# Adding the residual in the output transfer instead of on an engine

## The diff under test

SyncE stores resid (x + h + beta) into out, chunk by chunk, as soon as GpSimd has added beta to it. GpSimd, in place of its four adds, waits for the chunk's store and for its scaled rows, and issues a transfer that adds y_sb onto out in DRAM. VectorE's add of the last chunk is gone. SyncE waits for all five of these transfers at the end.

```diff
-        y_made = [sem(f"y_made{c}") for c in range(CHUNKS)]
-        out_stored = sem("out_stored")
+        resid_stored = [sem(f"resid_stored{c}") for c in range(CHUNKS)]
+        out_added = sem("out_added")
...
-                for c in ORDER:
-                    sp.wait_ge(y_made[c], 1)
-                    sp.dma_start(out_rows[c], y_sb[:, c * CHUNK:(c + 1) * CHUNK, :]).then_inc(out_stored, 16)
-                sp.wait_ge(out_stored, 16 * CHUNKS)
+
+                for n, c in enumerate(ORDER):
+                    sp.wait_ge(resid_made, n + 1)
+                    sp.dma_start(out_rows[c], resid[:, c * CHUNK:(c + 1) * CHUNK, :]).then_inc(resid_stored[c], 16)
+                for c in range(CHUNKS):
+                    sp.wait_ge(resid_stored[c], 16)
+                sp.wait_ge(out_added, 16 * CHUNKS)
...
-                pool.wait_ge(resid_made, CHUNKS)
-
-                for n, c in enumerate(ORDER[:-1]):
-                    y = y_sb[:, c * CHUNK:(c + 1) * CHUNK, :]
+
+                for n, c in enumerate(ORDER):
+                    pool.wait_ge(resid_stored[c], 16)
                     pool.wait_ge(y_scaled, n + 1)
-                    gp.tensor_tensor(y, y, resid[:, c * CHUNK:(c + 1) * CHUNK, :], ALU.add)\
-                        .then_inc(y_made[c], 1)
+                    gp.dma_start(out_rows[c], y_sb[:, c * CHUNK:(c + 1) * CHUNK, :], accum_op=ALU.add)\
+                        .then_inc(out_added, 16)
...
-                    if n == CHUNKS - 1:
-                        dve.wait_ge(y_scaled, CHUNKS)
-                        dve.wait_ge(resid_made, n + 1)
-                        v.tensor_tensor(tiles(y_sb, c), tiles(y_sb, c), tiles(resid, c), ALU.add)\
-                            .then_inc(y_made[c], 1)
```

## What the kernel has to compute

```python
h = jnp.maximum(_layernorm(x, axis=-1), 0.0)
u = par_u[0] * par_u[1] * (diag_u[:, None] * h[:nu] @ W_u) + h[:nu]      # nu = 2048
i = par_i[0] * par_i[1] * (diag_i[:, None] * h[nu:] @ W_i) + h[nu:]
e = jnp.concatenate([u, i], axis=0)
y = adj @ (adj.T @ e)
mu = jnp.mean(y, axis=-1, keepdims=True)
var = jnp.var(y, axis=-1, keepdims=True)
return x + (y - mu) * jax.lax.rsqrt(var + LN_EPS) * ln_gamma + ln_beta + h
```

## Where the time went without the edit

| | us |
|---|---|
| median of 3 runs | 384.38 (384.28 to 384.59) |
| the profiled execution | 384.35 |
| its span in the profile | 382.6 |
| TensorE matmul busy | 371.1 (97%) |
| VectorE busy | 273.9 (72%) |
| ScalarE busy | 210.3 (55%) |
| GpSimd busy | 153.7 (40%) |
| its granted TensorE clock, mean | 0.996 |

### Profiler output for the unedited kernel

One profiled execution on the slowest core, in us unless ns is written; L12 is line 12 of the kernel. 1 busy time (PEld: TensorE's weight loads), 2 busy tenths in 40 slices (PEclk: granted clock), 3 DMA queues, 4 the chain that ended last, 5 costly groups with the idle time before them and its releaser, 6 DMA issues.

```text
span 382.6 us, 9941 instructions
## 1 busy us (share of the span) xinstructions
PE 371.1 (97%) x4110; PEld 171.7 (45%) x4110; DVE 273.9 (72%) x269; ACT 210.3 (55%) x417; POOL 153.7 (40%) x159
## 2 busy tenths in 40 slices
PE   7899999999999999999999999999999999999992
PEld 7764545555545463334343333333343333635441
DVE  5997565998777676924992697299459928987436
ACT  4833655848546728118904960792288059573232
POOL 3894623615516326155014505160632236066005
PEclk9999999999999999999999999999999999999998
DMA  7999999999999999992999599979959995920003
GB/s 231 352 349 347 347 348 348 349 347 348 348 348 348 348 348 348 345 321 81 325 347 348 175 349 349 303 228 348 348 179 352 348 348 180 348 64 2 3 3 137
DMA packets 106080, 107.92 MB, mean 282 GB/s; under 512 B 2376, under 2 KB 104776, under 8 KB 106056
## 3 DMA queue, kind: packets, MB, share of 16 engines
q1 hardware_dynamic: 105760, 107.55, 88.0%
q10 hardware_dynamic: 296, 0.02, 0.1%
HBM read 106.25 MB, written 1.31 MB: 281 GB/s over the span
## 4 chain that ended last, share of the span: by engine, by line
PE 84%; SPq 10%; DMA 3%; DVE 2%; issue 0%; ACT 0%
PE banks L735 35%; PE banks L723 23%; PE banks L705 17%; SPq L248 9%; PE banks L747 9%; DMA a_in<-in_adj_dram 3%; DVE a_in L640 1%; PE banks L813 1%; SPq L240 1%; DVE var L632 0%; SPq L244 0%; SPq L243 0%; ACT a_in L472 0%; DVE a_in L644 0%; DVE a_in L627 0%
## 5 line engine op out<-in xcount | busy, mean ns | idle before, releaser
L555 DVE STREAM_TRANSPOSE at<-a_in 128x1024 f32<-128x1024 f32 x160 | 183.5, 1206 | 29.9 <-issue 23.4
L302 POOL TENSOR_TENSOR moved<-a_in,zero_sb 32x512 f32<-32x512 f32 x114 | 117.5, 1031 | 193.8 <-DMA a_in<-in_adj_dram 186.6
L735 PE MATMUL banks<-at,t_rep 32*64 32x512 f32 x2560 | 140.9, 589 | 0.3 <-DVE t_rep L575 0.3
L414 ACT COPY moved<-a_in 32x512 f32<-32x512 f32 x190 | 116.9, 615 | 23.5 <-DMA a_in<-in_adj_dram 19.0
L735 PEld LDWEIGHTS banks<-at,t_rep 32*64 32x64 f32 x2560 | 55.5, 132 | 84.4 <-issue 83.6
L705 PE MATMUL banks<-a_in,e_sb 128*64 128x256 f32 x800 | 88.7, 380 | 0.1
L723 PE MATMUL banks<-a_in,e_sb 128*64 128x512 f32 x400 | 87.0, 592 | 0.0
L426 ACT COPY tT_q<-tT_sb 32x256 f32<-32x256 f32 x160 | 64.5, 403 | 22.3 <-DVE tT_sb L568 18.9
L705 PEld LDWEIGHTS banks<-a_in,e_sb 128*64 128x64 f32 x800 | 56.4, 137 | 34.5 <-issue 6.2
L419 ACT COPY tT_hi<-banks 64x256 f32<-64x256 f32 x20 | 7.4, 369 | 99.1 <-PE banks L723 65.9
L723 PEld LDWEIGHTS banks<-a_in,e_sb 128*64 128x64 f32 x400 | 29.4, 137 | 56.8 <-issue 56.8
(11 more groups left out here) (54 smaller groups left out, 98.9 us busy)
## 6 DMA issues: line engine op xcount, KB each, us to landing
a_in<-in_adj_dram SPq DMA_DIRECT2D x100, 1024.0 KB, 10.1
resid<-in_x_dram SPq DMA_DIRECT2D x5, 256.0 KB, 4.0
out_dram<-a_in SPq DMA_DIRECT2D x5, 256.0 KB, 2.0
at<-in_L_gnn_W_u_dram SPq DMA_DIRECT2D x2, 16.0 KB, 3.8
at<-in_L_gnn_W_i_dram SPq DMA_DIRECT2D x2, 16.0 KB, 3.2
at<-in_L_gnn_par_u_dram ACTq DMA_DIRECT2D x1, 0.0 KB
at<-in_L_gnn_par_i_dram ACTq DMA_DIRECT2D x1, 0.0 KB
at<-in_L_gnn_diag_u_dram ACTq DMA_DIRECT2D x1, 8.0 KB, 4.1
```

The lines of the kernel that those rows point to most:

```text
L302: gp.tensor_tensor(dst, src, zero, ALU.subtract).then_inc(last_moved[b], 1)
L414: s.copy(dst, src).then_inc(last_moved[b], 1)
L555: v.transpose(dst, src).then_inc(turned[b][g], TURN // 2)
L735: ins = t.matmul(acc[h * D:(h + 1) * D, a, :], t_rep[a * Q:(a + 1) * Q, b, (k - a) % KQ, :], rows, start=(begin and k == 0), stop=(end and ...
```

## A guess before measuring

The prediction took the tail chain after the last matmuls over adj as the bound: from 378.92, 1.2 + 3.8 + 0.4 = 5.4 us instead of 3.7, 1.7 us longer, giving 386.1 us, range 384.2 to 389.2.

## Timing with the edit

The kernel now needs 0.84% more time.

The changed kernel takes 387.76 us (median, 387.35 to 388.19) where the kernel before takes 384.49 us: a ratio of 1.0084, 95% interval 1.0072 to 1.0096, so 3.3 us slower. The profiled execution took 387.53 us with a span of 385.7 us.

The account below looks back on a forecast made before the run.

Parts of the forecast that it names:

- No 1.02 us add on the path: After the last scaling: VectorE's 1.02 us residual add leaves the tail chain; GpSimd's four adds ran beside it, giving nothing.
- The early stores cost nothing: Five residual stores, the last from about 353.2 us: 2.0 us each, costing nothing, in place 20 us before the first scaled chunk.
- An issue on GpSimd takes 1.2 us, the wait and the end 0.4 us: In the tail after 378.92: 1.2 us estimated for GpSimd's software issue, 0.4 us for the wait and end.
- The rival of issues of over 1.5 us each: At the end: slower issues would queue the last transfers behind one another on GpSimd, ending near 389; no separate chance given.
- 3.8 us to landing after the issue: In the tail: the accumulating transfer lands between 4.0 and 6.0 us, less the part that was queueing, estimated 3.8 us.

## Review

### Why the prediction missed

The prediction was 386.1 us (1.7 us slower), from 5.4 us instead of 3.7 between the end of VectorE's last scaling and the end of the span (the tail). The measured time was 387.76 us, 3.3 us slower: the right direction, inside the range of 384.2 to 389.2, but the loss is about twice the one forecast.

**The main cause of the loss** is that a transfer which adds onto DRAM works the DMA engines far longer than a plain store, and that five of them come faster than the queues take them: 256 KB have 1.93 us of packet time on each of the 16 DMA engines, GpSimd's plain store of the same chunk 0.69 us. (Packets that overlap count twice in this.) That the accumulation costs is shown by taking it away and nothing else: with GpSimd issuing five plain stores the kernel took 384.27 us, against 384.70 us for the kernel before (ratio 1.0003, 0.9984 to 1.0022). The loss has two parts. One such transfer as the last of five, behind plain ones, gave 386.24 us; its tail from the last scaling to the end was 5.12 us against 3.33 us, so 1.79 us is the accumulating transfer's own. With all five accumulating, the tail was 6.40 us, though the last issue started at the same time (379.82 us against 379.85 us): 1.28 us is backlog (1.98 us by a second profile of the changed kernel, with a tail of 7.10 us). Each tail is read from one execution.

- "No 1.02 us add on the path": right. Together with what the software issue costs it made the tail 0.35 us shorter with plain stores, 3.33 instead of 3.68 us.
- "The early stores cost nothing": right. The kernel before with these five stores added took 384.69 us against 384.70. They had landed some 17 us before the first scaled chunk, not 20 as the prediction says, which changes nothing.
- "An issue on GpSimd takes 1.2 us, the wait and the end 0.4 us": a little low. In the changed kernel it was 0.5 us from the rows being ready to the start, 0.9 us of issue and 0.5 us from landing to the end, 2.0 us together instead of 1.6. The rival of issues of over 1.5 us each, which queue on GpSimd, did not come. The Trainium skill, DMA: Bandwidth & Descriptors, section "SWDGE vs HWDGE vs iDMA", says that an accumulating transfer can be issued from GpSimd only; no run here tried another engine.
- "3.8 us to landing after the issue": this treated the last transfer as alone. For such a one the sum was nearly right, 5.4 us of tail forecast and 5.12 us measured behind plain stores (5.37 us with the first four left out), but by luck in part: there it landed 3.1 us after the issue, less than 3.8, and the wait, the issue and the end took 2.0 us, more than 1.6.
- **The step that failed:** the term for landing, 3.8 us, had no queueing from this kernel's own earlier transfers. The last of five accumulating transfers landed 5.4 us after the start of its issue, 4.5 us after its end; behind plain stores it was 4.0 and 3.1 us. The prediction asked whether the issues would queue on GpSimd (they don't: leaving the first four out moved 386.24 to only 386.13 us), and did not ask it of the DMA engines. Each transfer brings 1.93 us of packet time (1.28 us at the 205 GB/s of full queues, an estimate), and the last three chunks are scaled 1.43 and 0.84 us apart. The Trainium skill, Collectives: The Full Stack, section "The bandwidth ceiling: the fold count and why AG ≠ RS ≠ AR", says of the reduce step of a ring that its add needs two source reads, so that it runs at half the rate of a copy. The trace of this kernel, which has no ring, fits that in kind, 205 GB/s of payload with full queues against 385 before; the reads themselves are not seen apart in it. By that rule (an estimate) each chunk would be twice the 0.69 us of a plain one, 1.4 us, still more than the 0.84 us between the last two.
- Halving the bytes of each accumulating transfer, with the issues as they were, brought the kernel to 385.38 us and took most of the backlog away: landing went from 3.2 us for the first to 3.6 us for the last, where at full size it went from 4.2 to 5.4 us. That is what a backlog in the queues would do, and not what a slow issue would.

These tails account for 6.40 - 3.68 = 2.72 us of the 3.3. In the profiled executions another 0.38 us had gone before the last scaling ended (379.30 instead of 378.92). The change did not make it by anything that it does: the 0.38 us stand in full at the first beta add (347.35 instead of 346.97), ahead of the first early store. In a second profile of the changed kernel it was 1.38 us, also in full at the first beta add; there the granted clock had fallen to 0.53 from 12 to 14 us, and 0.62 from 14 to 16 us. What made the 0.38 us, with the clock at 1.00, stays open; it is small beside the spread of the kernel before (384.06 to 386.15 us in 21 runs).

### What to carry to other kernels

An add that the transfer does is not free: price it by the time the DMA engines need for it, here 2.8 times the packet time of a plain store (1.93 against 0.69 us), not by the engine's add that it saves (1.02 us). When several such transfers end a kernel, set their work in the queues against the distance between the chunks; where it is longer, the last one waits for the others though its issue does not. It should fit better where the queues are idle and nobody waits than in the tail; no run here tried such a place.

### What the runs showed of the hardware

- GpSimd's issue of 256 KB took 0.54 to 0.56 us as a plain store (the first of a kernel 0.71 and 0.74) and 0.86 to 1.02 us as an accumulating one, with half the bytes as well. It started 0.5 to 0.6 us after the rows it waited for, even on an idle GpSimd. The Trainium skill, Perfetto Trace Analysis, section "DMA Instruction — SWDGE (GPSIMD)", says that the recorded end of such an instruction is that of descriptor making and not of the data; the trace agrees, the fifth ended at 380.75 and packets ran until about 384.7.
- The plain stores from GpSimd used 400 packets for 1.31 MB, the accumulating ones 720, as many as SyncE's plain stores before, which needed 0.70 us of packet time each and moved 385 GB/s. So the number of packets is not what makes the accumulating ones slow.
- An accumulating transfer with empty queues starts slowly: in the kernel in which only the last one accumulates, the windows from 381.0 to 382.5 us show shares of 0.64 to 1.02 at 66 to 82 GB/s, and only after that 197 GB/s. Why, no run here tells.
